# A scan's input written to PSUM instead of SBUF, in a Macaron block (MoE, Mamba, MoE), with a new order of the steps

**Trace summary.** One profiled execution on the slowest core, in us unless ns is written; L12 is line 12 of the kernel. 1 busy time (PEld: TensorE's weight loads), 2 busy tenths in 40 slices (PEclk: granted clock), 3 DMA queues, 4 the chain that ended last, 5 costly groups with the idle time before them and its releaser, 6 DMA issues. The chain is left out here.

```text
span 796.7 us, 8988 instructions
## 1 busy us (share of the span) xinstructions
PE 494.6 (62%) x2468; PEld 351.5 (44%) x2468; DVE 563.8 (71%) x854; ACT 440.3 (55%) x635; POOL 321.3 (40%) x226
## 2 busy tenths in 40 slices
PE   1099459977659868421644742228777871789990
PEld 1078347754435556100212310017454751668980
DVE  5623325359998989999987999998977796533421
ACT  3354255687858978622348563137897860445540
POOL 1500430717452332657433359733333238530303
PEclk9999869987979999655855755559987985799996
DMA  9810120121100000001000000100000001421201
GB/s 318 317 37 14 50 66 24 60 61 47 30 4 21 14 14 14 26 10 27 1 0 1 0 17 24 53 13 1 27 14 24 14 28 36 105 65 54 73 28 49
DMA packets 41021, 35.50 MB, mean 45 GB/s; under 512 B 3976, under 2 KB 35984, under 8 KB 40976
## 3 DMA queue, kind: packets, MB, share of 16 engines
q1 hardware_dynamic: 36880, 26.54, 10.4%
q0 software_dynamic: 4096, 8.40, 3.8%
HBM read 19.72 MB, written 15.20 MB: 44 GB/s over the span
## 5 line engine op out<-in xcount | busy, mean ns | idle before, releaser
L631 POOL TENSOR_TENSOR y<-y,prod 128x1024 f32<-128x1024 f32 x64 | 153.5, 2398 | 209.8 <-DVE prod L1197 182.7
L1188 DVE TENSOR_TENSOR_SCAN state<-ring 128x512 f32<-128x512 f32 x128 | 186.0, 1486 | 4.9 <-ACT ring L780 2.7
L1124 DVE TENSOR_TENSOR h<-act,ps_b 128x512 f32<-128x512 f32 x106 | 72.6, 684 | 107.3 <-PE ps_b L846 76.9
L880 PE MATMUL ps_d<-w_sb,hT 128*128 x848 | 120.9, 287 | 18.6 <-ACT hT L700 17.5
L880 PEld LDWEIGHTS ps_d<-w_sb,hT 128*128 128x128 f32 x848 | 111.4, 198 | 38.2 <-issue 33.3
L780 ACT ACTIVATE ring<-dt,a_neg 128x512 f32<-128x512 f32 x128 | 86.2, 714 | 64.0 <-DVE state L1188 63.6
L603 POOL DMA_INDIRECT x_slots<-normed,slot x64 | 69.0, 1078 | 122.8 <-DVE slot L1083 105.9
L694 ACT ACTIVATE act<-ps_a 128x512 f32<-128x512 f32 x106 | 63.3, 597 | 69.6 <-DVE h L1124 40.2
L615 POOL DMA_INDIRECT y_got<-y_slots,slot x64 | 67.2, 1050 | 83.0 <-DMA y_slots<-y_sorted 62.5
L700 ACT ACTIVATE hT<-ps_t 128x512 f32<-128x512 f32 x106 | 63.0, 595 | 43.7 <-PE ps_t L868 43.5
L1197 DVE TENSOR_TENSOR prod<-state,ps_C 128x1024 f32<-128x1024 f32 x64 | 78.0, 1218 | 7.0 <-PE ps_C L932 3.0
(11 more groups left out here) (127 smaller groups left out, 831.2 us busy)
## 6 DMA issues: line engine op xcount, KB each, us to landing
x_sorted<-x_slots SPq DMA_DIRECT2D x22, 256.0 KB, 2.8
y_slots<-y_sorted SPq DMA_DIRECT2D x22, 256.0 KB, 2.2
ring<-w SPq DMA_DIRECT2D x8, 512.0 KB, 7.7
x_slots<-y_got SPq DMA_DIRECT2D x4, 512.0 KB, 9.3
w_sb<-w SPq DMA_DIRECT2D x8, 256.0 KB, 8.1
x_sorted<-x_slots SPq DMA_DIRECT2D x6, 192.0 KB, 2.5
y_slots<-y_sorted SPq DMA_DIRECT2D x6, 192.0 KB, 2.0
res<-x SPq DMA_DIRECT2D x4, 256.0 KB, 11.1
```

Source lines behind the costliest of these rows:

```text
L631: nc.gpsimd.tensor_tensor(y[:, :, :], y[:, :, :], prod[:, n % 2], ALU.add).then_inc(y_added, 1)
L880: last = nc.tensor.matmul(tile(ps_d, j), hT[:, f * 128:(f + 1) * 128], w2_sb[:, bass.ds(e, 1), f, :], start=(f == 0), stop=(f == FC - 1))
L1124: TT(h[:, q % 2, :], act[:, :], ps_b[q % 2][:, :], ALU.mult).then_inc(h_done, 1)
L1188: nc.vector.tensor_tensor_scan(state_sb[:, i, :], decay[:, n % RING_A, i * L:(i + 1) * L], drive[:, i, :], 0.0, ALU.mult, ALU.add).then_in ...
```

**Starting point.**

| what | value |
|---|---|
| median of 3 executions | 798.98 us (798.82 to 804.35) |
| the profiled execution, its time / its span | 798.88 us / 796.7 us |
| busy of the span: VectorE, TensorE, ScalarE, GpSimd | 563.8, 494.6, 440.3, 321.3 us |
| first and last scan (L1188), start | 178.2 us, 658.0 us |
| drive (L1180), x64 | 77.7 us, mean 1214 ns |
| read (L1197), x64 | 78.0 us, mean 1218 ns |
| decay (L780), x128 | 86.2 us, mean 714 ns |
| B's and C's products (L924, L932), x64 each | means 472 and 470 ns, 0.59 us each in 500 to 516 us |
| h (L1124), x106 | 72.6 us, mean 684 ns |
| blocks of groups 4 and 5, 15 each | in 684 to 775 us, one act every 2.9 us |

**Reference program.**

```python
x = x + 0.5 * moe(layernorm(x))      # 8 experts, top 2, F = 512
x = x + mamba(layernorm(x))          # DI = 256 channels, DS = 16 states
x = x + 0.5 * moe(layernorm(x))      # the same weights

def moe(x):                          # tokens 2048 x 128
    mult1, mult2, idx = sparse_mixer_top2(x @ gate_w.T)
    for e in range(8):
        w_tok = mult1 * (idx[:, 0] == e) + mult2 * (idx[:, 1] == e)
        h = silu(x @ w1[e].T) * (x @ w3[e].T)
        out = out + w_tok[:, None] * (h @ w2[e].T)

def mamba(x):
    xs, z = split(x @ in_proj_w.T)
    u = silu(causal_conv4(xs) + conv_b)
    dt_r, Bm, Cm = split(u @ x_proj_w.T)
    dt = softplus(dt_r @ dt_proj_w.T + dt_proj_b)
    def step(h, t):                  # for each token, h is 256 x 16
        h = h * exp(dt[t] * A) + (dt[t] * u[t]) * Bm[t]
        y[t] = sum_over_states(h * Cm[t])
    return ((y + u * D) * silu(z)) @ out_proj_w.T
```

**Modification.** The drive is no longer written to SBUF but to PSUM, over two banks, and the second of them is also the bank into which B's row is spread; so B's product of the next state waits until the second scan of this state is done, where it waited for the drive. C keeps a bank of its own. The bank that this takes comes from up_b, which had two in turn and has one: it waits for the h of the block before, where it waited for the one two blocks before. The SBUF that the drive leaves holds a fourth decay buffer. `plan` gets other durations, a model of VectorE and GpSimd slowing each other down in place of excluding each other, the scan taken out of those that this concerns, and a table of offsets per kind of step, AHEAD (59 lines of entries, of which the diff below shows two), in place of zeros; all engines' lists change with it.

```diff
 BC_ROWS = 96
-RING_A = 3
+RING_A = 4
...
 HOP = 0.1
+SLOWED = 0.55
 LOOK = 0.3
-AHEAD = (0,) * (2 * NG + B + 1)
-
-
-def plan():
-
-    ops, of, home = {}, {}, [2 * NG + B]
+LATE_COST, SWAP_COST = 3, 4
+AHEAD = {
+    ('x_in', 0): 209, ('x_in', 1): -59, ('x_in', 2): -219, ('late_in',): 201, ('zero_in',): -101, ('w2_in',): 113,
+    ('load_w',): 200, ('split_hi',): -151, ('split_lo',): 529, ('a_exp',): -303, ('a_neg',): -194, ('conv_w',): 4,
...
+    ('out_add', 3): 158,
+}
+
+
+def steps():
+
+    ops = {}
 
...
-        of[step] = home[0]
         ops[step] = (engine, us, [a for a in after if a], lag, alone, table, holds, frees)
     for b in range(B):
-        op("in", 0.0, ("x_in", b), lag=3.0 + 8 * (b > 0))
-    op("in", 0.0, ("late_in",), lag=28.0)
-    op("in", 0.0, ("zero_in",), lag=14.0)
-    op("in", 0.0, ("w2_in",), lag=36.0)
+        op("in", 0.0, ("x_in", b), lag=4.5 + (24.5 + b) * (b > 0))
+    op("in", 0.0, ("late_in",), lag=36.0)
+    op("in", 0.0, ("zero_in",), lag=18.0)
+    op("in", 0.0, ("w2_in",), lag=30.0)
     for e in range(E):
         op("SP", 0.1, ("load_w", e), e >= STAGING and ("split_lo", e - STAGING), e > 0 and ("load_w", e - 1),
-           lag=4.0 + 2.4 * min(e, 3))
+           lag=4.0 + 1.9 * e + (2 if e >= 4 else 0))
...
-            op("PE", 0.11 * width(m), ("turn_x", m), ("load_x", m), holds=("x_lo", m))
+            op("PE", 0.11 * width(m), ("turn_x", m), ("load_x", m), m > 0 and ("x_lo", m - 1), holds=("x_lo", m))
...
-                op("PE", 0.72, ("up_a", q), ("x_lo", m), ("regs", n), q > 0 and ("act", q - 1), q == 0 and ("split_lo", E - 1),
+                op("PE", 0.75, ("up_a", q), ("x_lo", m), ("regs", n), q > 0 and ("act", q - 1), q == 0 and ("split_lo", E - 1),
                    q > 0 and ("up_a", q - 1))
-                op("PE", 0.72, ("up_b", q), ("up_a", q), q >= 2 and ("h", q - 2))
+                op("PE", 0.75, ("up_b", q), ("up_a", q), q > 0 and ("h", q - 1))
...
             n = b * DS + s
-            op("PE", 0.25, ("B", b, s), ("bc", b), n > 0 and ("drive", *state(n - 1)))
+            op("PE", 0.3, ("B", b, s), ("bc", b), n > 0 and ("scan", *state(n - 1), 1))
             op("DVE", 1.21, ("drive", b, s), ("B", b, s), ("dtu", b, 0), ("dtu", b, 1), n > 0 and ("scan", *state(n - 1), 1))
             for i in range(DH):
-                op("ACT", 0.6, ("decay", b, s, i), ("sp_dt", b, i), b == 0 and ("a_neg",), b == 0 and ("split_lo", E - 1),
+                op("ACT", 0.71, ("decay", b, s, i), ("sp_dt", b, i), b == 0 and ("a_neg",), b == 0 and ("split_lo", E - 1),
                    n >= RING_A and ("scan", *state(n - RING_A), DH - 1), table="e")
-                op("DVE", 1.21, ("scan", b, s, i), ("decay", b, s, i), ("drive", b, s), n > 0 and ("read", *state(n - 1)), alone=True)
-            op("PE", 0.25, ("C", b, s), ("bc", b), n > 0 and ("read", *state(n - 1)))
+                op("DVE", 1.21, ("scan", b, s, i), ("decay", b, s, i), ("scan", b, s, 0) if i else ("drive", b, s), n > 0 and ("read", *state(n - 1)))
+            op("PE", 0.3, ("C", b, s), ("bc", b), n > 0 and ("read", *state(n - 1)))
             op("DVE", 1.21, ("read", b, s), ("C", b, s), ("scan", b, s, 0), ("scan", b, s, 1), n >= 2 and ("y_add", *state(n - 2)))
...
+
+    return ops
+
+
+def kin(step):
+
+    stage = step[0]
+    if stage in ("stats", "rstd", "nmr", "norm"):
+        return step[:3]
+    if stage in ("load_x", "turn_x", "x_hi", "x_rest", "x_lo", "evac", "store"):
+        return stage, GROUP_OF[step[1]]
+    if stage in ("up_a", "act", "up_b", "h", "turn_h", "hT", "down"):
+        return stage, set_of(step[1])[0]
+    if stage in ("load_w", "split_hi", "split_lo"):
+        return (stage,)
+    return step[:2]
+
...
-    rest = {}
+    level = {}
     for s in reversed(topo):
-        rest[s] = ops[s][1] + max((rest[t] + HOP + (ops[s][3] if ops[t][0] != ops[s][0] else 0.0) for t in then[s]), default=ops[s][3])
-
-    level = dict(rest)
-    for s in ops:
-        rest[s] += AHEAD[of[s]]
+        level[s] = ops[s][1] + max((level[t] + HOP + (ops[s][3] if ops[t][0] != ops[s][0] else 0.0) for t in then[s]),
+                                   default=ops[s][3])
+    return then, level
+
+
+def plan(ahead=AHEAD):
+
+    ops = steps()
+    then, level = distances(ops)
+    rest = {s: level[s] + ahead.get(kin(s), 0) for s in ops}
...
+
+    def beside(start, us, until):
+
+        return start + us / SLOWED if us <= (until - start) * SLOWED else start + us + (until - start) * (1 - SLOWED) if until > start else start + us
 
...
-                    start = max(start, port["POOL" if e == "DVE" else "DVE"])
-                swap = 1.3 if table and table != loaded else 0.0
-                offers.append((start, swap, s))
+                offers.append((start, 1.3 if table and table != loaded else 0.0, s))
             if offers:
                 soon = min(start + swap for start, swap, s in offers)
                 start, swap, s = min((o for o in offers if o[0] <= soon + LOOK),
-                                     key=lambda o: 3 * o[0] + 4 * o[1] - rest[o[2]])
+                                     key=lambda o: LATE_COST * o[0] + SWAP_COST * o[1] - rest[o[2]])
...
         stop = start + us + swap
+        if alone and e == "DVE":
+            stop = beside(start, us, port["POOL"])
+        if alone and e == "POOL" and port["DVE"] > start:
+            longer = beside(start, port["DVE"] - start, stop) - port["DVE"]
+            clock["DVE"] += longer
+            port["DVE"] += longer
...
 
-        ring = sb("ring", [128, RING_A + 1, DH * L])
-        decay, staged = ring[:, 0:RING_A], ring
-        drive = ring[:, RING_A, :].rearrange("p (i l) -> p i l", l=L)
+        decay = sb("decay", [128, RING_A, DH * L])
+        staged = decay
 
         in_x, cast_sb = prod[:, 0, 0, 0:DI], prod[:, 1, 0, 0:160]
         tri_sb, pick_sb = cast_sb[:, 0:128], cast_sb[:, 128:160]
@@ -415,10 +503,12 @@
         zeros = y_got[:, :, :, :].rearrange("p c t h -> p (c t h)")
 
         ps_a = bank("ps_a")
-        ps_b = [bank(f"ps_b{i}") for i in range(2)]
+        ps_b = bank("ps_b")
         ps_t = bank("ps_t")
         ps_d = bank("ps_d")
-        ps_B = bank("ps_B")
+
+        drive = bank("drive", (128, DH, L))
+        ps_B = drive[:, 1, :]
         ps_C = bank("ps_C")
         scratch = bank("scratch")
...
                 sc.wait_ge(sp_dt_done, NTH["sp_dt", b, i])
-                if n == 0:
+                if n < RING_A:
                     sc.wait_ge(w_lo_done, E)
                     sc.wait_ge(a_neg_done, 1)
                 if n >= RING_A:
...
             def up_b(q):
-                if q >= 2:
-                    pe.wait_ge(h_done, q - 1)
-                products(ps_b[q % 2], q, F).then_inc(up_b_done, 1)
+                if q:
+                    pe.wait_ge(h_done, q)
+                products(ps_b, q, F).then_inc(up_b_done, 1)
 
...
                 if n:
-                    pe.wait_ge(drive_done, n)
-                nc.tensor.matmul(ps_B[:, :], pick_bf[0:BC_ROWS, s:s + 1].broadcast_to([BC_ROWS, 128]), bc[:, b % 2, :],
+                    pe.wait_ge(scan_done, DH * n)
+                nc.tensor.matmul(ps_B, pick_bf[0:BC_ROWS, s:s + 1].broadcast_to([BC_ROWS, 128]), bc[:, b % 2, :],
                                  start=True, stop=True).then_inc(B_done, 1)
...
-                TT(h[:, q % 2, :], act[:, :], ps_b[q % 2][:, :], ALU.mult).then_inc(h_done, 1)
+                TT(h[:, q % 2, :], act[:, :], ps_b[:, :], ALU.mult).then_inc(h_done, 1)
...
@@ -1173,11 +1263,9 @@
                 dve.wait_ge(B_done, n + 1)
                 if s == 0:
                     dve.wait_ge(dtu_done, DH * (b + 1))
-                if n == 0:
-                    dve.wait_ge(w_lo_done, E)
                 if n:
                     dve.wait_ge(scan_done, DH * n)
-                TT(drive, dtu[:, b % 2], ps_B[:, :].unsqueeze(1).broadcast_to([128, DH, L]), ALU.mult).then_inc(drive_done, 1)
+                TT(drive[:, :, :], dtu[:, b % 2], ps_B.unsqueeze(1).broadcast_to([128, DH, L]), ALU.mult).then_inc(drive_done, 1)
 
             def scan(b, s, i):
                 n = b * DS + s
```

More of the change, by code:

```diff
@@ L79 @@
 HOP = 0.1
+SLOWED = 0.55
 LOOK = 0.3
-AHEAD = (0,) * (2 * NG + B + 1)
-def plan():
-    ops, of, home = {}, {}, [2 * NG + B]
+LATE_COST, SWAP_COST = 3, 4
+AHEAD = {
+    ('x_in', 0): 209, ('x_in', 1): -59, ('x_in', 2): -219, ('late_in',): 201, ('zero_in',): -101, ('w2_in',): 113,
+    ('load_w',): 200, ('split_hi',): -151, ('split_lo',): 529, ('a_exp',): -303, ('a_neg',): -194, ('conv_w',): 4,
+    ('stats', 'ffn', 0): 236, ('nmr', 'ffn', 0): 5, ('norm', 'ffn', 0): -374, ('turn', 0): -29, ('gate', 0): 112,
+    ('score', 0): 52, ('rank', 0): 143, ('place', 0): -51, ('regs', 0): -6, ('scatter', 0): 131, ('weigh', 0): -600,
+    ('gate_exp', 0): -45, ('load_x', 0): -93, ('turn_x', 0): -43, ('x_hi', 0): 181, ('x_lo', 0): 11,
```

(82 more changed lines are left out.)

**Effect.** The edit saved 11.4% of the run time.

The changed kernel takes 708.78 us (707.58 to 709.55, 4 runs), the one before 799.17: a ratio of 0.886, with an interval of 0.882 to 0.889.

The account below looks back on a forecast made before the run. The prediction took VectorE to bound the kernel between the first scan at 178 us and the last at 658. Its sum was 799 - 31 (scan) + 5 (waits) - 27 (order) = 746 us, range 715 to 775.

Parts of the forecast that it names:

- The scan: VectorE's 128 scans: reading the drive from PSUM, each takes about 1.21 us beside GpSimd's addition, giving back 31 us.
- The added waits: B's product waiting for the second scan and up_b for the h before: mostly hidden, 5 us allowed for both.
- The order: New offsets in all engines' lists: blocks moved forward from behind the scans and scans starting earlier, worth 27 us, least certain.
- the earlier start: Before the first scan, where VectorE is half busy: scans start some 5 us earlier.
- the tail's gain: Behind the last scan: half of one group's 15 blocks moved forward, 22 us.

**Why the prediction was right in direction and too small in size.**

**The main cause.** The change is worth 90 us (799.2 to 708.8) because two things come together: the scan no longer waits while GpSimd adds, and the order of all steps is a new one, found by a search in which the scan is free to run beside the addition. Neither does it alone. With the old order kept and GpSimd's addition cut to a sixteenth, the kernel took 760.9 us (ratio 0.950, 40 us less). With the new order kept and the drive (the scan's input, dt * u * B) put back into SBUF, it took 782.8 us (ratio 0.979, 18 us less than the kernel before). With the new order, the drive in SBUF and the light addition, it took 706.9 us (0.882). So the new order, with the fourth decay buffer and the two added waits that came with it, is worth 54 us (0.950 to 0.882) where scans aren't held up and 18 us where they are; and GpSimd's addition costs 40 us in the old order and, with the drive in SBUF, 74 in the new.

**The scan: right in mechanism, and its size close.** I read from the scan's mean of 1486 ns against its median of 1215, and from the drive's 1.21 us beside the same GpSimd addition, that a scan with an operand in PSUM would take 1.21 us, and give back 31 us in sum. It takes 1209 ns, 1221 at most, and the sum fell from 186.0 to 151.3 us, 35 us less. The 31 mixed two counts: 186.0 us has the overlap of neighbouring scans counted once, 128 x 1.21 has it twice; 128 x (1486 - 1210) ns is 35 us. With the old order and a light addition the kernel gave back 40 us, so the delay was on the path, as I had said; some of the 40 comes from other VectorE steps. The Trainium skill (SBUF — State Buffer, "SBUF: two separate sides") says that VectorE and GpSimd share a pair of SBUF ports as an exclusive lock, that a VectorE instruction with two inputs in SBUF takes it against a GpSimd instruction that reads SBUF, and that whichever starts second waits for the other's whole instruction. The traces agree: with the drive in SBUF two scans that began 0.05 us behind an addition of 2.36 us took 4.50 us, and with it in PSUM 2.33 beside an addition of 2.38; and where the scan with both inputs in SBUF began 0.03 us ahead, it took its 1.23 us and the addition 3.33.

What I missed is that the delay belongs to the order, not to the kernel: it is what is left of GpSimd's additions when scans begin. The old plan kept scans and additions apart in its model; in its trace 39 scans still began during one, with 38 us of them left, and the scans paid 35 us. The new plan lets them run together, since the scan is free of them: 79 scans begin during an addition. The same lists with the drive in SBUF have 81 us of delay in the scans, 31 of them in the 16 states whose scans come right behind the product that GpSimd then adds.

**The added waits: over-priced.** I allowed 5 us for B's row waiting for the second scan and for up_b waiting for the h before. With the drive in SBUF and a light addition, taking both waits back made 706.9 us into 705.6, which is within the noise.

**The order: the step that failed.** I put the new order at 27 us: 22 for half of one group's 15 blocks moved forward out of the tail, and 5 for scans that start earlier. Measured, beside scans that nothing holds up, it is 54 us, twice as much. With the measured sizes the sum would have been 799 - 40 + 1 - 54 = 706 us, so of the 37 us between the forecast and the result 27 are this term, and the rest is the scan and the waits. Between the two kernels with the light addition, old order and new, the spans differ by 55 us: 15 up to the first scan (178.8 to 163.8), 19 in the scans' stretch (448.2 to 428.9) and 21 behind it (133.9 to 113.2). So the earlier start was three times my 5, the tail's gain was near my 22 but not for my reason, and the stretch was not in my sum at all. Between the kernel before and the changed one:

- the scans start 14 us earlier (178.2 to 164.3 us);
- the tail is 27 us shorter (137.5 to 110.7 us), and only 4 of its 30 blocks left it. Nearly all of it is the gap behind the last scan, in which the next group was still being routed: its first block came 26 us behind the last scan, and comes 1.3 us behind it. In the first 26.8 us there TensorE is busy 24.4 us, where it was 8.2;
- inside the scans' stretch VectorE, relieved, would have gone idle. With the old order and the light addition it was idle 61.0 us there; with the new one 34.1 us, while the blocks done in the stretch rose from 46 to 53.

**How little the new memory does alone.** With the search's table of offsets emptied, and the drive in PSUM, the fourth decay buffer and the new durations kept, the kernel took 803.2 us, as slow as before (ratio 1.003), though its scans summed to 150.8 us: VectorE was idle 90 us between the first and the last. My sum added terms of memory and order as if each stood by itself. Without the offsets the order wastes all that the scans give back; it also differs from the old order, so the run doesn't say what a drive in PSUM would give with the old lists kept.

**Left open.** What the fourth decay buffer is worth alone wasn't tried: ScalarE's idle time before decays that waited for a scan fell from 63.6 to 31.5 us, off VectorE's path. Nor was the old memory given a search of its own: the new plan and its offsets on it took 808.8 us, with 104 us more in the scans than the changed kernel, but those offsets were found for other dependencies. So that part of the order's 54 us which the old memory could have had is not known, nor is it known how much of the 54 is the offsets, the new durations or the new model of GpSimd, and why a search found this order.

**What to carry to other kernels.**

Where two engines hold each other up, the delay in one profile is the price at that order only; price the removal as the freedom that a new order gets, and test it by making the other engine's work small, in the old order and in the new. When a kernel's order comes from a search, take the search as a term of its own, and look for its gain in gaps (here the routing behind the last scan) and not only in work that moves. An extra wait on a cyclic buffer can be nearly free: here B's wait and one bank less for up_b cost about 1 us in 707, within the noise.

**What the runs showed of the hardware.**

- A scan of 128 x 512 in float32 takes 1.21 us with both inputs in SBUF or with one in PSUM; a product of 128 x 1024 that writes PSUM over one of its own inputs takes 1.22 us, and to SBUF 1.21.
- A scan with both inputs in SBUF that begins during GpSimd's addition is longer by nearly all that is left of it: with the new lists and the drive in SBUF, 76 us for 83 us left, over 55 scans. With one input in PSUM, 79 scans began during an addition, with 93 us left, and none took over 1.22 us.
- The wait goes to whichever comes second. Where such a scan began 0.03 us ahead of the addition, the scan took 1.23 us and the addition 3.33 in place of 2.36. The additions seldom come second in this kernel, so their mean hardly shows it (2428 ns with 81 us of delay on the scans, 2368 with none).
